# A graph layer on one core: half of the bias rows, the last closings, the root weights and two small tables change engine or place

**Trace summary.** How to read it: one execution, slowest core, us unless ns; L and a number is a source line. 1 busy time by engine, 2 the same in 40 slices (tenths; PEclk the granted TensorE clock), 3 DMA queues, 4 the chain that set the end, 5 groups by cost and what they waited for, 6 DMA issues and landing times. The chain is left out here.

```text
span 600.8 us, 14536 instructions
## 1 busy us (share of the span) xinstructions
PE 530.6 (88%) x4138; PEld 456.4 (76%) x4138; DVE 486.3 (81%) x1370; ACT 361.2 (60%) x1104; POOL 372.3 (62%) x398
## 2 busy tenths in 40 slices
PE   0259999999999999999999999999899998999971
PEld 0239898989888888988888887888677777778751
DVE  8636676777778878878898888898988989899986
ACT  6736767666766666666666655665555556555530
POOL 6777677777777677776777766666665666650000
PEclk9999999999999999999999999999999999999995
DMA  8898867677787777988789697788879678867524
GB/s 256 291 179 160 152 137 155 137 160 149 140 155 170 137 151 148 181 161 156 154 147 182 144 179 133 159 150 161 162 137 168 139 145 167 153 129 146 101 42 68
DMA packets 237012, 92.21 MB, mean 153 GB/s; under 512 B 216446, under 2 KB 222720, under 8 KB 236836
## 3 DMA queue, kind: packets, MB, share of 16 engines
q1 hardware_dynamic: 222194, 79.18, 64.6%
q0 software_dynamic: 12544, 6.45, 9.0%
q10 hardware_dynamic: 2196, 5.66, 3.0%
HBM read 71.58 MB, written 14.41 MB: 143 GB/s over the span
## 5 line engine op out<-in xcount | busy, mean ns | idle before, releaser
L155 POOL DMA_INDIRECT xg<-in_x_dram,src_idx x368 | 348.0, 946 | 155.6 <-issue 93.8
L911 PE MATMUL bank<-w_bd,spread 128*128 128x128 f32 x1764 | 219.0, 279 | 20.8 <-DVE placed L667 20.6
L911 PEld LDWEIGHTS bank<-w_bd,spread 128*128 128x128 f32 x1764 | 205.3, 192 | 29.3 <-DVE placed L667 28.5
L689 DVE TENSOR_TENSOR agg<-agg,bank 128x99 f32 (+4 forms) x392 | 114.4, 292 | 47.2 <-issue 12.4
L655 DVE SCALAR_TENSOR_TENSOR spread<-bank,maps 128x1024 f32<-128x1024 f32 x98 | 119.6, 1221 | 17.2 <-ACT spread L812 7.8
L835 ACT ACTIVATE onehot<-iota_row,minus_plane 128x128 f32<-128x128 f32 x392 | 126.4, 409 | 0.0
L923 PE MATMUL bank<-placed,onehot 128*128 128x198 f32 (+4 forms) x784 | 122.6, 298 | 2.8 <-DVE agg L689 2.7
L923 PEld LDWEIGHTS bank<-placed,onehot 128*128 128x128 f32 x784 | 106.5, 192 | 4.6 <-issue 2.7
L807 ACT ACTIVATE sq<-bank 128x128 f32<-128x128 f32 x98 | 27.2, 277 | 110.3 <-PE bank L893 110.3
L667 DVE TENSOR_TENSOR placed<-scaled,bank 128x384 f32<-128x384 f32 (+4 forms) x98 | 66.0, 674 | 0.6 <-PE bank L911 0.6
L709 DVE TENSOR_TENSOR node<-node,bank 128x512 f32<-128x512 f32 x49 | 33.6, 685 | 36.1 <-PE bank L970 36.1
(11 more groups left out here) (116 smaller groups left out, 543.0 us busy)
## 6 DMA issues: line engine op xcount, KB each, us to landing
maps<-basis_maps SPq DMA_DIRECT2D x392, 128.0 KB
node<-in_x_dram SPq DMA_DIRECT2D x48, 256.0 KB, 5.4
out_dram<-node SPq DMA_DIRECT2D x48, 256.0 KB, 3.5
xg<-in_x_dram,src_idx POOLq DMA_INDIRECT x368
agg<-zeros ACTq DMA_DIRECT2D x1, 5120.0 KB, 28.2
basis_maps<-maps_r SPq DMA_DIRECT2D x1, 1024.0 KB, 14.5
basis_maps<-maps_r SPq DMA_DIRECT2D x1, 512.0 KB, 10.9
attr_r<-in_edge_attr_dram ACTq DMA_DIRECT2D x1, 384.0 KB
```

Of the source, the lines that this page charges most:

```text
L155: return nc.gpsimd.indirect_dma_start(out=rows, out_offset=None, in_=x, in_offset=bass.IndirectOffsetOnAxis(idx, 0)).then_inc(landed, 16)
L689: nc.vector.tensor_tensor(a, a, ps_win[t][:, 0:win * CW], ALU.add).then_inc(S["win_added"], 1)
L911: last = nc.tensor.matmul(ps_msg[:, 0:GT * C], spread[g % 2][:, n, :], w_bd[:, k, :], start=(n == 0), stop=(n == K - 1))
```

**Old kernel.**

| what | us |
|---|---|
| median of three runs (603.65 to 607.49) | 605.88 |
| the profiled execution | 602.47 |
| its span, first to last instruction | 600.8 |
| PE busy (share of the span) | 530.6 (88%) |
| VectorE busy | 486.3 (81%) |
| GpSimd busy | 372.3 (62%) |
| ScalarE busy | 361.2 (60%) |

**Reference program.**

```python
h = jnp.maximum(_layernorm(x, axis=-1), 0.0)
basis = _basis(edge_attr)                                   # 9 numbers of each edge (3 x 3 hats)
messages = jnp.einsum('ek,ei,kio->eo', basis, h[src], weight)
out = zeros.at[dst].add(messages)
degree = zeros.at[dst].add(1)
out = out / jnp.maximum(degree, 1.0)[:, None]
out = out + h @ root_w.T + root_b
return x + out
```

**Change tried.**

1. The bias of odd chunks leaves PE. POOL adds it to `node` in SBUF, one add of 128 x 512 from a new table `bias` that holds the bias on all partitions; it stands in POOL's queue behind the gathers of group 2c + 10 (at most 97). `add_root` of an odd chunk no longer waits for PE.
2. PE's set-up turns the root weights behind the tables; VectorE copies them last. The small steps that make `bias_parts` go ahead of the weights. The load of the bias, and a new one of it onto 128 partitions, go ahead of the weights in SP's queue.
3. `rstd` and the degrees are written to bank 7 of PSUM, no longer to SBUF.
4. Chunks 42 to 48 (those that close in step 96 or later) are closed by POOL: VectorE writes the whole mean, 16 blocks, to SBUF in one operation (`mean_for_pool`), and POOL adds it to `node`.

```diff
+BIAS_LAG = 10
@@ load_tables
                 load_rows(src_r[:], src, idx_rows_in)
+                sp.dma_start(bias_r[:], root_b.rearrange("(a c) -> a c", a=1).broadcast_to([3, C])).then_inc(bias_in, 16)
+                sp.dma_start(bias[:], root_b.rearrange("(a c) -> a c", a=1).broadcast_to([P, C])).then_inc(bias_all_in, 16)
                 for q in range(4):
...
-                sp.dma_start(bias_r[:], root_b.rearrange("(a c) -> a c", a=1).broadcast_to([3, C])).then_inc(bias_in, 16)
@@ turn_tables
                 pe.wait_ge(consts_made, CONSTS)
-                pe.wait_ge(root_in, 4 * 16)
-                nc.tensor.transpose(bank[3][:, 0:P], root_bd[:], ident[:]).then_inc(root_up, 1)
                 pe.wait_ge(step_done, TABLE_STEPS + 1)
...
                 last.then_inc(tables_up, 1)
+                pe.wait_ge(root_in, 4 * 16)
+                nc.tensor.transpose(bank[3][:, 0:P], root_bd[:], ident[:]).then_inc(root_up, 1)
@@ the loop, helpers
-            pv_rdeg, pv_mean = bank[7][:, 0:CB], bank[7][:, CB:CB + DIRECT * C]
+            pv_deg, pv_mean = bank[7][:, 0:CB], bank[7][:, CB:CB + DIRECT * C]
+            pv_rstd = [bank[7][:, CB + DIRECT * C + n * GT:CB + DIRECT * C + (n + 1) * GT] for n in range(2)]
+            def on_pool(c):
+                return c % 2 == 1
+            def pool_biases_after(g):
+                return [c for c, s in enumerate(fronts)
+                        if on_pool(c) and min(max(s + BIAS_LAG, EARLY), closes[c] - 1, GRP - 1) == g]
+            POOL_CLOSES = [c for c in range(NCH) if closes[c] >= GRP - 2]
@@ block.gpsimd
+                        def add_bias(c):
+                            pool.wait_ge(T["summed"], c + 1)
+                            pool.wait_ge(bias_all_in, 16)
+                            nodes = node[c % RING][:].rearrange("p (b c) -> p b c", b=CB)
+                            nc.gpsimd.tensor_tensor(nodes, nodes, bias[:].unsqueeze(1).broadcast_to([P, CB, C]), ALU.add
+                                                    ).then_inc(T["pool_biased"], 1)
+                        def close_nodes(c):
+                            pool.wait_ge(T["mean"], c + 1)
+                            pool.wait_ge(T["pool_biased"], (c + 1) // 2)
+                            nc.gpsimd.tensor_tensor(node[c % RING][:], node[c % RING][:], means[c % 2][:], ALU.add
+                                                    ).then_inc(T["pool_closed"], 1)
...
                             for t in range(GT):
                                 gather(xg[slot][:, t * C:(t + 1) * C], src_idx[:, g * GT + t:g * GT + t + 1], landed[slot])
+                            for c in pool_biases_after(g):
+                                add_bias(c)
+                        for c in POOL_CLOSES:
+                            close_nodes(c)
@@ block.vector
-                            nc.vector.reciprocal(rstd[g % 2][:], std[g % 2][:]).then_inc(S["rstd_done"], 1)
+                            nc.vector.reciprocal(pv_rstd[g % 2], std[g % 2][:]).then_inc(S["rstd_done"], 1)
...
                         def add_root(c):
-                            dve.wait_ge(T["biased"], c + 1)
+                            dve.wait_ge(T["part"], c + 1)
+                            if not on_pool(c):
+                                dve.wait_ge(T["biased"], c // 2 + 1)
...
-                            nc.vector.tensor_scalar(deg[:], sums_of(c)[:, :, C], 1.0, None, ALU.max).then_inc(T["deg"], 1)
+                            nc.vector.tensor_scalar(pv_deg, sums_of(c)[:, :, C], 1.0, None, ALU.max).then_inc(T["deg"], 1)
...
-                            nc.vector.reciprocal(pv_rdeg, deg[:]).then_inc(T["rdeg"], 1)
+                            nc.vector.reciprocal(pv_deg, pv_deg).then_inc(T["rdeg"], 1)
...
+                        def mean_for_pool(c):
+                            dve.wait_ge(T["rdeg"], c + 1)
+                            dve.wait_ge(T["summed"], c + 1)
+                            if c - 2 in POOL_CLOSES:
+                                dve.wait_ge(T["pool_closed"], c - 2 - POOL_CLOSES[0] + 1)
+                            nc.vector.tensor_tensor(blocks(means[c % 2][:], CB), sums_of(c)[:, :, 0:C],
+                                                    pv_deg.unsqueeze(2).broadcast_to([P, CB, C]), ALU.mult
+                                                    ).then_inc(T["mean"], 1)
...
-                            if s in close:
+                            if s in close and close[s] not in POOL_CLOSES:
                                 add_mean(close[s])
@@ block.tensor
-                            if s in summing:
+                            if s in summing and not on_pool(summing[s]):
                                 add_bias(summing[s])
```

More of the change, by code:

```diff
@@ L115, in build_gnn @@
         quarter = sb("quarter", [P, C])
+        bias = sb("bias", [P, C])
         ones = sb("ones", [3, P], BF16)
@@ L413, in make_tables @@
                 clear()
[L415 to L428 removed]
+                dve.wait_ge(root_up, 1)
+                nc.vector.tensor_copy(root_t[:], bank[3][:, 0:P]).then_inc(root_turned, 1)
                 dve.wait_ge(bias_parted, 1)
@@ L482, in build_gnn @@
             std = [tmp(f"std{s}", [P, GT]) for s in range(2)]
-            rstd = [tmp(f"rstd{s}", [P, GT]) for s in range(2)]
             scaled = [tmp(f"scaled{s}", [P, GT, MAX_WIN]) for s in range(2)]
@@ L486, in build_gnn @@
             placed = [tmp(f"placed{s}", [P, GT, MAX_WIN, CW]) for s in range(2)]
+            means = [tmp(f"means{s}", [P, CC]) for s in range(2)]
             nrelu = tmp("nrelu", [P, CC])
```

62 lines of the change are left out of this document (34 added, 28 removed).

**Predicted.** Early steps were taken as PE-bound, with VectorE as full as its chained window adds allow towards the end. Bias -7.7, bank +0.5, end -0.5, set-up 0 gave -7.7 us: 605.88 to 598.2, range 592 to 607.

**Effect.** New time over old: 0.9940, so faster.

The changed kernel takes 600.35 us (median of 10 runs, 598.54 to 601.58); the kernel before took 603.51 on the same chips (10 runs, 600.32 to 607.49). The ratio is 0.9940, with a 95% interval of 0.9916 to 0.9965: a small, clear gain of 0.6%, inside the 1% that was called "the same". The forecast was 598.2, a gain of 7.7 us; the runs show 3.2. The time lies inside the range, but less than half of the forecast gain arrived. In the profiled executions the span fell from 600.8 to 598.7 us.

What follows compares the result with a forecast made beforehand.

Steps and rivals of the forecast that it cites:

- the same: Whole kernel: a change within one per cent, 6.1 us, which a measurement can hardly tell from none; chance 0.35.
- bias, chunks 1 to 21: Steps 5 to 45: ten odd chunks save PE 0.51 us each, 5.1 us; chunk 21 saves VectorE's wait, 0.97.
- bias, chunk 29: Behind step 49: VectorE's wait before `add_root` of this chunk goes, 0.96 us.
- bias, chunk 43: Behind step 49: VectorE's wait before `add_root` of this chunk goes, 0.69 us.
- other steps to 96: Bank: reciprocals of degrees read PSUM, 248 instead of 228 ns, 49 times; 0.5 us counts behind step 49.
- the end, up to SP's drain: Last seven chunks: last mean 2.6 us earlier, stall 1.1, last closing 1.0 longer; net -0.5 us.
- set-up: Before the loop: first maps at best 0.9 us earlier, weight queue perhaps pushed 1.5 us; taken as 0.
- the border: Step 49 (chunk 23): before it PE's saved time counts, from there only a wait of VectorE that goes.
- the lead is not kept: Rival: VectorE bounds most steps behind step 18, only chunks 1 to 7 pay on PE; gain about 3, 602.9; chance 0.17.
- POOL becomes the bound: Rival: at 2.8 us an add POOL issues group 60 over 11 us late; time about 614; chance 0.07.
- the stall: Before the mean of chunk 44: VectorE waits 1.1 us for POOL to add bias 47 and close chunk 42.
- VectorE is held by POOL's adds: Rival: VectorE's operations overlapping POOL's adds stand still, 28 us on the bounding engine; time 626; chance 0.10.

Runs made afterwards that it cites:

- experiment 1: Changed kernel with only the 128-row load of the bias moved on SP, from ahead of the weight loads to behind the maps' way to DRAM: 596.76 us, ratio 0.9888.
- experiment 8: Changed kernel with both bias loads moved behind the weights and VectorE's bias steps last in the set-up, root weights still turned last: 596.46 us, ratio 0.9858.
- experiment 2: Changed kernel with loads kept, but VectorE makes the tables first and only then waits for the weights: 597.70 us, ratio 0.9893 to the kernel before.
- experiment 3: Changed kernel with all chunks closed by VectorE, none by POOL: 597.56 us, ratio 0.9888 to the kernel before.
- experiment 4: Changed kernel with POOL closing the first five of the seven last chunks and VectorE the last two: 596.92 us, ratio 0.9870 to the kernel before.
- experiment 10: Kernel before with only the inverse deviations and degrees put in VectorE's PSUM bank: 603.83 us, ratio 1.0012.
- experiment 5: Changed kernel with inverse deviations and degrees back in SBUF, the adds on POOL kept: 607.26 us, ratio 1.0048 to the kernel before.
- experiment 6: Changed kernel with POOL adding the bias twice for the odd chunks 1 to 39, first into an unread buffer: 608.62 us, ratio 1.0070 to the kernel before.
- experiment 7: Kernel before with the bias of odd chunks on POOL alone, its 128-row load behind the maps' way to DRAM: 603.56 us, ratio 0.9973.

**Why the prediction was right and wrong.**

The time came nearer to the forecast than the gain did, and that is luck: the forecast took its 7.7 us off a median of three runs, 605.88, and ten runs of the kernel before have a median of 603.51. What counts is the sum. In its order, against the profiled execution (span 600.8 to 598.7):

```
term                           predicted   measured   from
bias, chunks 1 to 21             -6.07      -5.97     step 5 to 49: +3.98 to -1.99
bias, chunk 29                   -0.96      -1.24     step 60 to 64
bias, chunk 43                   -0.69      -1.06     step 88 to 92
other steps to 96                +0.5       +0.17     what is left (the bank's price was put here)
the end, up to SP's drain        -0.5       -0.28     step 96 to 98 -0.93; then 21.27 for 20.62
set-up                            0         +3.98     step 5
behind SP's drain                 -         +2.30     3.8 for 1.5
sum                              -7.7       -2.10
```

**The bias.** The mechanism and its sizes held. PE's 0.51 us shows step by step, at nine of the eleven odd chunks up to 21 (0.41 and 0.27 us at chunks 13 and 19, where less was expected), the border lay where it was put, and the two later chunks gave a little more than the wait that went. The two rivals that put less on it, "the lead is not kept" and "POOL becomes the bound", did not come.

**POOL's add** measured 1.28 us against the 1.4 taken. *GPSIMD Engine Reference* of the Trainium skill (section Elementwise, side-by-side cycle accounting) gave an estimate of 1.35; the trace agrees to about a twentieth. At this price the lag was absorbed, as counted. The tightest place lay somewhat ahead of group 60: with twice the adds VectorE waited for groups between 296 and 330 us.

**The set-up is the step that failed.** "I take 0", with bounds of -0.9 and +1.5, was off by 4. Its price for the load ahead of the weights, "a ninth" of their own 13 us, assumed that the queue only grows by the rows that are put in front (how the loads did land stands under what stays open). In fact the last weights went from 17.7 to 28 us, seven times the 1.5 us of that estimate, and VectorE, which waits for them ahead of the tables, passed it on: the first maps went out at 34.99 us, where the prediction had named 29.5 as a sign of being wrong. Moving the loads back (experiments 1 and 8) or putting the tables ahead of the weights (experiment 2) each returned most of it. The other half of the step, that the tables come up earlier since PE no longer waits for the root weights, could not show: PE's part was early, VectorE's was held by the weights.

**The end.** The net up to SP's drain came to -0.28 where -0.5 was put, but that is luck, as its terms were off and made up for one another. VectorE's last mean starts only 1.3 us earlier (0.93 up to step 98 and 0.37 behind it), or some 1.6 without the stall, where 2.6 was put; the stall was 0.34 us instead of 1.1; the last closing took 2.03 us from the start of its mean, 0.5 more than before instead of 1.0; and the last store took some 0.5 us longer to SP's drain. What the prediction did not have at all is the drain: it reckoned the last closing "through POOL" as one add and one signal, and looked for no cost of POOL being the last engine at work. That cost 2.3 us, and experiments 3 and 4 took it away.

**The bank.** Its price, half a microsecond, is within what experiment 10 can tell from nothing. Its worth was seen only through a rival: "VectorE is held by POOL's adds" was put at 0.10, and the prediction said that by the rule of the Trainium skill it falls away, as deviations and degrees stand in PSUM. Experiment 5 shows that the rival's mechanism is real and that the bank is what holds it off. The rival's price of 28 us was too high, since it counted every overlap: only some operations that work in SBUF alone were held, and the bank undone costs 6.9 us. Two steps of that argument missed. The short add was not the only operation left exposed: the mask of `rel` and `iota_row` reads two SBUF tiles as well, and in experiment 6 one lasted 1864 ns. And the gathers do read a tile, `src_idx`, as their own rows say; beside them the longest short add of the kernel before took 286 ns all the same, against a median of 250.

**What stays open.** Why a load of 128 short rows ahead of the weights moves their landing by 10 us is not settled. The DMA views of the kernel before and of the changed one give KB and us to landing (median of the four loads):

```profile
w_c<-in_L_gnn_weight_dram SPq DMA_DIRECT2D x4, 36.0 KB, 6.4
...
w_c<-in_L_gnn_weight_dram SPq DMA_DIRECT2D x4, 36.0 KB, 13.7
```

Each of these loads signals its landing sixteen times. Counted off in the order of issue, the four weight loads were through by 7.7, 8.7, 13.3 and 17.7 us before, and by 12.3, 16.8, 21.6 and 28.1 now, with the 128-row load through by 8.8. So the loads came in turns, 4.4 to 6.5 us apart in these two: before, two weight loads shared the first turn; now the 128 rows had it to themselves, and the last weights came two turns later, which is the 10 us. In experiments 1 and 8 one weight load was through by 9.0 and 8.4 us, and the last by 23.7 and 21.8. What sets the turns, and how many loads share the first, is open. All this happens while the zero fill of 5 MB is under way (it was issued at 4.23 us, the weights now at 4.72 to 6.79). That the two get into each other's way there was argued, and the attempt to show it failed.

**What to carry to other kernels.**

A change that moves work to GpSimd is priced by what it does to VectorE's operands: look for every operation of VectorE that would stand beside the new work and reads two tiles from SBUF, or is a `tensor_scalar` from SBUF to SBUF, and put one operand of it, or its result, in PSUM, as here, where the same edit was worth 0 without the adds and 6.9 us with them. Do not let GpSimd be the last engine at work: let its last instruction end some 7 us ahead of the last landing (its drain lasted 6.6 us beyond it here), or give the last pieces to another engine. And a small load put ahead of a large one at the start is no small edit: read which engine stands waiting for the large one, and what is queued behind that wait. Here its price followed the turns in which the loads landed, not its rows.

**What the hardware showed that I had not expected.**

- POOL's drain at the end of its block took 7.92 to 7.94 us in all twelve kernels with adds on POOL, of which 6.6 lay beyond its last add (590.56 to 597.2 in the changed kernel); in the kernel before also 6.6 beyond its last gather. SP's took 7 ns.
- Where one of the two stood still in the changed kernel and in experiments 5 and 7, it was VectorE, also where its operation began first by the profile (155.90 against 156.51, held until 157.83); POOL's adds stayed at 1.26 to 1.30 us. In experiment 6 an add of POOL gave way once, to a mask that had begun 0.09 us ahead of it: 1.74 us.
- An update of one row, 72 numbers in int32 from SBUF to SBUF, took 1.25 us instead of 0.18 beside POOL's last add (589.36 us, off the path).
